# Per-graph hand-over between layers, a second side-buffer group in layer 0, and new orders for the first groups

**Profiler page.** The page is one execution under the profiler, slowest core; times in us unless marked ns, Lnnn a source line. Parts: engine busy times, 40 slices in busy tenths (PEclk is TensorE's granted clock), DMA queues, the critical chain, the costliest instruction groups (busy, mean ns, idle before and its releaser), DMA issues.

```text
span 494.8 us, 10178 instructions
## 1 busy us (share of the span) xinstructions
PE 471.4 (95%) x3086; PEld 404.3 (82%) x3086; DVE 431.4 (87%) x1335; ACT 432.2 (87%) x1023; POOL 362.7 (73%) x446
## 2 busy tenths in 40 slices
PE   7869887999999999999999999999999999999986
PEld 6757685889898989888888989898888888778775
DVE  7688789989999999999999999999989987976644
ACT  2898879899999999999999999999999898887742
POOL 6954768887877979788888879797885967663431
PEclk9898999999999999999999999999999999999999
DMA  6992000000000000000000000000000000000001
GB/s 170 248 290 61 1 1 3 1 1 1 3 23 2 23 1 23 1 24 1 10 13 3 23 1 24 0 23 2 23 1 24 2 23 0 24 1 21 14 8 44
DMA packets 20635, 14.37 MB, mean 29 GB/s; under 512 B 2656, under 2 KB 17760, under 8 KB 20576
## 3 DMA queue, kind: packets, MB, share of 16 engines
q1 hardware_dynamic: 19728, 13.41, 9.9%
q10 hardware_dynamic: 848, 0.23, 0.2%
HBM read 9.44 MB, written 4.19 MB: 28 GB/s over the span
## 4 chain that ended last, share of the span: by engine, by line
PE 80%; DVE 9%; ACT 5%; issue 3%; POOL 2%; DVEq 0%; POOLq 0%
PE ps_side L2672 8%; PE ps_row L2535 5%; PE ps_row L2561 5%; PE ps_side L2678 4%; PE ps_side L2680 4%; PE ps_side L2679 4%; PE ps_z L2678 4%; PE ps_z L2680 4%; PE ps_z L2679 4%; PE ps_side L2535 4%; PE ps_row L2647 3%; PE ps_L L2640 3%; PE ps_row L2657 2%; PE ps_L L2535 2%; PE ps_hn L2678 2%
## 5 line engine op out<-in xcount | busy, mean ns | idle before, releaser
L427 POOL TENSOR_TENSOR diff<-hTf,gate_r 128x512 f32<-128x512 f32 x48 | 64.1, 1344 | 26.7 <-ACT gate_r L894 26.7
L793 ACT ACTIVATE prob_L<-prob_L,negm_L 128x128 f32<-128x128 f32 x188 | 73.0, 399 | 0.5 <-DVE negm_L L1676 0.5
L411 POOL TENSOR_TENSOR rstd_L<-veps_L,minus_half 128x4 f32<-128x4 f32 x63 | 68.3, 1084 | 5.2
L432 POOL TENSOR_TENSOR hT_lo<-hTf,hT_hi 128x512 fp32r<-128x512 f32 x32 | 42.3, 1321 | 36.1 <-ACT hT_hi L900 35.9
L1631 DVE SCALAR_TENSOR_TENSOR xn_L<-x_sb,stats_L,rstd_L 128x128 f32<-128x128 f32 x192 | 58.4, 368 | 9.7 <-ACT hN L852 3.9
L2672 PE MATMUL ps_side<-adj_sb,hN 128*128 128x128 f32 x384 | 51.5, 277 | 0.3 <-ACT hN L906 0.3
L2672 PEld LDWEIGHTS ps_side<-adj_sb,hN 128*128 128x128 f32 x384 | 48.0, 191 | 3.7 <-ACT hN L906 1.2
L456 POOL TENSOR_SCALAR mask_L<-adj_sb 128x512 bf16<-128x512 int32 x31 | 47.7, 1538 | 1.6 <-ACT adj_sb L915 1.6
L1619 DVE BATCH_NORM_STATS2 stats_L<-x_sb 128x6 f32<-128x256 f32 x126 | 47.5, 421 | 0.9
L1726 DVE TENSOR_TENSOR ag_lo<-ps_side,ag_hi 128x512 fp32r<-128x512 f32 x48 | 32.6, 680 | 11.1 <-ACT ag_hi L867 11.0
L1747 DVE SCALAR_TENSOR_TENSOR gate_z<-gate_z,diff 128x512 f32<-128x512 f32 x48 | 33.8, 705 | 8.5 <-POOL diff L427 8.3
(11 more groups left out here) (242 smaller groups left out, 1561.1 us busy)
## 6 DMA issues: line engine op xcount, KB each, us to landing
out_dram<-x_sb SPq DMA_DIRECT2D x16, 256.0 KB, 2.3
x_sb<-in_x_dram SPq DMA_DIRECT2D x1, 768.0 KB, 7.8
adj_sb<-in_adj_dram SPq DMA_DIRECT2D x1, 768.0 KB, 6.6
x_sb<-in_x_dram SPq DMA_DIRECT2D x2, 256.0 KB, 4.5
adj_sb<-in_adj_dram SPq DMA_DIRECT2D x2, 256.0 KB, 4.9
w_ih_sb<-in_L_gnn_w_ih_dram SPq DMA_DIRECT2D x1, 192.0 KB, 4.6
w_hh_sb<-in_L_gnn_w_hh_dram SPq DMA_DIRECT2D x1, 192.0 KB, 4.7
w_l_sb<-in_L_gnn_weight_dram SPq DMA_DIRECT2D x1, 192.0 KB, 3.7
```

The lines of the kernel that those rows point to most:

```text
L411: nc.gpsimd.tensor_tensor(rstd[u][:, :], veps[u][:, :], minus_half[:, :], ALU.pow).then_inc(rstd_done[s], 1)
L427: nc.gpsimd.tensor_tensor(diff[k][:, :], hTf[k][:, :], gate_r[k][:, :], ALU.subtract).then_inc(diff_done[k], 1)
L432: nc.gpsimd.tensor_tensor(hT_lo[k + 1][:, :], hTf[k + 1][:, :], hT_hi[k + 1][:, :].bitcast(F32), ALU.subtract).then_inc(new_hT_lo[k], 1)
L793: last = nc.scalar.activation(part(prob[u], b), part(prob[u], b), ACT.Exp, bias=negm[u][:, b:b + 1], scale=-1.0, accum_out=psum_row[u][:, ...
```

**Timings so far.**

- time, median of 3 (lowest to highest): 497.51 us (496.29 to 497.89)
- time of the profiled execution: 496.87 us
- its span in the profile: 494.8 us
- busy: TensorE (PE): 471.4 us (95%)
- busy: VectorE (DVE): 431.4 us (87%)
- busy: ScalarE (ACT): 432.2 us (87%)
- busy: GpSimd (POOL): 362.7 us (73%)
- mean granted TensorE clock: 0.993
- chain that ended last: PE 80%, DVE 9%, ACT 5%, issue 3%, POOL 2%

**Reference program.**

```python
h = relu(layernorm(x)); x = x + L0(h, adj)   # attention, softmax, elu, projection han_w
h = relu(layernorm(x)); x = x + L1(h, adj)   # relation scores h*a_rel*h^T + cos(time), softmax, mix
h = relu(layernorm(x)); x = x + L2(h, adj)   # projection, attention, softmax, mix
h = relu(layernorm(x)); x = x + L3(h, adj)   # three GRU steps
# a GRU step: m = h @ weight[i]; aggr = A^T m; gates from w_ih @ aggr and w_hh @ h
# r, z = sigmoid(...); n = tanh(i_n + r*h_n); h = (1-z)*n + z*h
```

**Change tried.** Hand-over by graph: the semaphores of the normalised tile, of the leaky step, of the exponentials and of the attention's addition are raised after each of the four graphs, and their readers wait for the graph they need where they go graph by graph. `SIDE` becomes (1, 3), so layer 0 of group 3 works in the side buffers too. `weight_products()` stands later in TensorE's order, `neighbour_sum(1, 0)` waits for layer 0 of group 3, and the orders of the first groups are new on all engines. In the steady part and at the end, single neighbours change places (about one to three pairs for each engine and group). No arithmetic is changed; 24 of the 64 `keep_clock_up` matmuls, those on `ps_mix`, are gone, and 40 remain.

```diff
-        SIDE = (1,)
+        SIDE = (1, 3)
...
+        def graphs_of(g):
+            return GB * (g + 1)
...
 # ScalarE
             def exponentials(s, g):
-                act.wait_ge(leaky_done[s], g + 1)
                 u = of(s, g)
                 for b in range(GB):
-                    last = nc.scalar.activation(part(prob[u], b), part(prob[u], b), ACT.Exp,
+                    act.wait_ge(leaky_done[s], GB * g + b + 1)
+                    nc.scalar.activation(part(prob[u], b), part(prob[u], b), ACT.Exp,
...
-                last.then_inc(prob_done[s], 1)
+                        .then_inc(prob_done[s], 1)
...
 # VectorE
             def norm_stats(s, g):
...
-                    dve.wait_ge(layer_done[before], g + 1)
+                    if before == "L0":
+                        dve.wait_ge(layer_done["L0"], g + 1)
...
                 for b in range(0, GB, 2):
+                    if s in ("L2", "L3"):
+                        dve.wait_ge(layer_done[before], GB * g + b + 2)
...
             def inverse_sum(s, g):
-                dve.wait_ge(prob_done[s], g + 1)
+                dve.wait_ge(prob_done[s], graphs_of(g))
 # normalise, leaky and add_attention: then_inc on each of the four instructions, not on the last
...
 # TensorE
-            def transpose_graphs(dst, src, done):
+            def transpose_graphs(dst, src, done, written=None, before=0):
                 for b in range(GB):
+                    if written is not None:
+                        pe.wait_ge(written, before + b + 1)
                     last = nc.tensor.transpose(part(dst, b), part(src, b), ident[:, :])
...
             def open_layer(s, g):
...
+                if s == "L2":
+                    wait_from(pe, hT_hi1_done, g)
+                    transpose_graphs(ps[u], xn[u], xT_in_psum[s], xn_done["L2"], GB * g)
...
             def prob_transposed(s, g):
-                pe.wait_ge(prob_done[s], g + 1)
-                transpose_graphs(ps[s], prob[s], probT_in_psum[s])
+                pe.wait_ge(leaky_done[s], graphs_of(g))
+                transpose_graphs(ps[s], prob[s], probT_in_psum[s], prob_done[s], GB * g)
...
 # TensorE's order in the fill
-            keep_clock_up(4, ps_mix, (layer_done["L0"], 1))
+            open_layer("L0", 3)
             mix("L1", 0, xn["L1"])
             mix_0(2)
-            weight_products()
+            project("L0", 3, (values_copied["L0"], 2))
+            pieces_transposed("L0", 3)
+            open_layer("L1", 1)
+            scores_0(3)
+            open_layer("L2", 0)
+            scores_1(1)
+            project("L2", 0, (values_copied["L0"], 2))
             han_projection(2)
-            keep_clock_up(2, ps_mix)
-            open_layer("L0", 3)
-            open_layer("L1", 1)
-            open_layer("L2", 0)
-            project("L0", 3, (values_copied["L0"], 2))
-            scores_1(1)
-            project("L2", 0, (values_copied["L0"], 3))
...
+            project("L0", 4, (values_copied["L2"], 0))
...
+            weight_products()
...
-            neighbour_sum(1, 0, (layer_done["L0"], 1))
+            neighbour_sum(1, 0, (layer_done["L0"], 3))
```

More of the change, by code:

```diff
@@ L504, in _ @@
             score_pieces_0(2)
-            attention_mask("L0", 2)
+            attention_mask("L0", 3)
+            residual_and_bias(1)
+            rsqrt("L0", 3)
             attention_mask("L1", 1)
+            rsqrt("L1", 1)
+            score_pieces_0(3)
+            rsqrt("L2", 0)
+            attention_mask("L2", 0)
             residual_and_bias(2)
[L508 to L512, removed]
             score_pieces_2(0)
@@ L940, in _ @@
             sum_above_one(0)
+            exponentials("L0", 1)
             relu_transposed("L0", 2)
-            exponentials("L0", 1)
+            layer_1_input(0)
             copy_values_0(2)
-            layer_1_input(0)
             relation_transposed(0)
+            copy_pieces("L0", 2)
             elu_negative(1)
             elu_exp(1)
-            copy_pieces("L0", 2)
             relu_part("L1", 0)
             relu_part("L0", 2)
-            edges_in_place(0)
             exponentials("L1", 0)
@@ L954, in _ @@
             copy_prob("L1", 0)
+            relu_transposed("L0", 3)
             sum_above_one(1)
             elu_negative(2)
+            copy_values_0(3)
+            layer_1_input(1)
             elu_exp(2)
             sum_above_one(2)
-            layer_1_input(1)
-            relu_transposed("L0", 3)
+            copy_pieces("L0", 3)
             relation_transposed(1)
+            relu_part("L0", 3)
             relu_transposed("L2", 0)
-            copy_values_0(3)
+            exponentials("L0", 3)
+            copy_values(0)
             relu_part("L1", 1)
-            copy_values(0)
-            copy_pieces("L0", 3)
+            edges_in_place(0)
             exponentials("L1", 1)
             copy_pieces("L2", 0)
-            relu_part("L0", 3)
+            elu_negative(3)
             copy_prob("L1", 1)
             relu_part("L2", 0)
-            exponentials("L0", 3)
+            elu_exp(3)
             exponentials("L2", 0)
+            relu_transposed("L0", 4)
+            copy_prob("L2", 0)
             layer_1_input(2)
-            copy_prob("L2", 0)
             relation_transposed(2)
-            elu_negative(3)
-            elu_exp(3)
+            sum_above_one(3)
             relu_part("L1", 2)
-            sum_above_one(3)
+            copy_values_0(4)
             open_nodes(0)
             exponentials("L1", 2)
-            relu_transposed("L0", 4)
             open_state(0)
             open_state_hi(0)
+            sum_hi(1, 0)
             copy_prob("L1", 2)
-            copy_values_0(4)
             relu_transposed("L2", 1)
-            sum_hi(1, 0)
-            copy_pieces("L0", 4)
             copy_values(1)
             edges_in_place(1)
+            copy_pieces("L0", 4)
             add_hidden_bias(1, 0)
             relu_part("L0", 4)
+            layer_1_input(3)
             reset_gate(1, 0)
-            layer_1_input(3)
+            exponentials("L0", 4)
             copy_pieces("L2", 1)
-            exponentials("L0", 4)
             update_gate(1, 0)
@@ L1009, in _ @@
             new_nodes(1, 0)
+            new_hi(1, 0)
             exponentials("L1", 3)
             relu_transposed("L0", 5)
+            copy_prob("L1", 3)
             sum_hi(2, 0)
-            copy_prob("L1", 3)
+            add_hidden_bias(2, 0)
+            edges_in_place(2)
             copy_values_0(5)
             open_nodes(1)
-            add_hidden_bias(2, 0)
+            reset_gate(2, 0)
+            layer_1_input(4)
             open_state(1)
-            reset_gate(2, 0)
             open_state_hi(1)
             copy_pieces("L0", 5)
-            layer_1_input(4)
             update_gate(2, 0)
@@ L1028, in _ @@
             exponentials("L0", 5)
+            reset_gate(1, 1)
             add_hidden_bias(1, 1)
-            reset_gate(1, 1)
+            copy_pieces("L2", 2)
+            relation_transposed(4)
+            update_gate(1, 1)
+            new_nodes(2, 0)
             new_hi(2, 0)
[L1032 to L1035, removed]
             relu_part("L2", 2)
@@ L1038, in _ @@
             sum_hi(3, 0)
+            candidate(1, 1)
             elu_exp(5)
+            relu_part("L1", 4)
             exponentials("L2", 2)
-            update_gate(1, 1)
+            new_hi(1, 1)
+            copy_prob("L2", 2)
             add_hidden_bias(3, 0)
[L1043 to L1046, removed]
             reset_gate(3, 0)
@@ L1054, in _ @@
             candidate(3, 0)
+            update_gate(3, 0)
+            open_nodes(2)
             add_hidden_bias(2, 1)
-            open_nodes(2)
             copy_values_0(6)
@@ L1060, in _ @@
             open_state_hi(2)
+            layer_1_input(5)
+            relu_transposed("L2", 3)
             sum_hi(1, 2)
-            relu_transposed("L2", 3)
+            candidate(2, 1)
             copy_pieces("L0", 6)
-            candidate(2, 1)
             update_gate(2, 1)
             copy_values(3)
-            layer_1_input(5)
+            add_hidden_bias(1, 2)
             relu_part("L0", 6)
-            add_hidden_bias(1, 2)
             new_hi(2, 1)
@@ L1574, in _ @@
             new_nodes(1, 15)
+            add_hidden_bias(3, 14)
             sum_hi(2, 15)
+            candidate(3, 14)
             add_hidden_bias(2, 15)
+            reset_gate(2, 15)
             update_gate(3, 14)
-            reset_gate(2, 15)
-            candidate(3, 14)
             candidate(2, 15)
@@ L1719, in add_attention @@
                     xg = graph(x_sb, g, b)
-                    last = nc.vector.scalar_tensor_tensor(xg, part(ps[s], b), rinv[s][:, b:b + 1],
-                                                          xg, ALU.mult, ALU.add)
-                last.then_inc(layer_done[s], 1)
+                    nc.vector.scalar_tensor_tensor(xg, part(ps[s], b), rinv[s][:, b:b + 1],
```

(109 more changed lines are left out.)

223 lines of the change are left out of this document (107 added, 116 removed).

**Forecast.** It took TensorE to bound the kernel from about 90 us and hand-overs between VectorE, ScalarE and TensorE to bound the fill. Terms of -2 - 2 + 0.5 + 0.5 = -3 us gave 494.5 us, range 490.5 to 498.5 us.

**Effect.** Change in run time: -0.68%.

The changed kernel takes 493.31 us (median of 6, 492.59 to 494.42) against 496.57 us for the kernel before on the same chip: ratio 0.9932, 95% interval 0.9917 to 0.9948, that is 3.3 us or 0.7% faster. The profiled execution took 493.44 us with a span of 491.3 us.

A forecast was written before the change was run, and what follows sets the result against it.

The forecast's parts named there:

- the steady part keeps its pace: From about 90 us on, TensorE shows no idle time and loses no work, so the change can win only in the fill.
- waits and signals by graph in the steady part: Added waits and signals for each graph should cost little, being satisfied by then: 0.5 us allowed in all.
- The strongest way to the other side: Signals load VectorE and ScalarE, or some 200 waits at 20 ns cost 4 us: about 499 us; slower by over 0.3%: 0.18.
- the hand-over by graph brings 2 us: Fill, first group's attention layers: earlier exponentials and transposes save about 1.4 us per layer, 2 us in all, part already hidden.
- the sum of overlaps: Per attention layer of the first group: 0.9 us from exponentials after the first leaky step, 0.5 us from transposes by graph.
- layer 0 of group 3 in the side buffers: Fill: moved forward, it uses idle TensorE and ScalarE time, gaining 2 us at most.
- the later weight folding: Fill: folding moved behind layer 0 of group 3 costs 0.5 us, as the first GRU step needs it.
- the time that can be won: Fill, 40 to 90 us: 7.7 us TensorE idle plus 7.3 us unused matmuls, a 15 us pool, mostly not to be had.
- the total of 3 us: Whole kernel: the forecast gain, giving 494.5 us; chance of faster by over 0.3%: 0.62.

**Why the prediction was right in its number and wrong in half of its reasons.**

The main cause of the measured 3.3 us: the fill before the first GRU step became 3.4 us shorter (the first neighbour sum, TensorE's first product of a GRU step, starts at 65.2 us instead of 68.6 us), and two parts of the change are enough for it. The time encoding (the Sin on ScalarE) put ahead of the first exponentials, alone in the old kernel, took 3.0 us off (ratio 0.9940); the hand-over by graph alone took 2.1 us off (0.9958); the two together 4.1 us (0.9918). The full change, with 0.9932, is no better than these two. Both parts work by shorter waits and by a TensorE clock that falls less: among executions with a mean granted clock of 0.998 or more the three kernels are 2.1, 1.1 and 3.2 us below the kernel before.

- That the steady part keeps its pace, as no work of TensorE is removed and its engine has no idle time: right. From the first to the last neighbour sum it is 413.5 us before and 413.4 us after.
- That waits and signals by graph in the steady part cost 0.5 us: a small overestimate. The pace shows no cost (413.3 us with the hand-over by graph alone), and the normalisation's instructions take 368 ns with a signal each as without. The strongest way to the other side, 20 ns at each added wait or 4 us in all, a price that stood on no row, is refuted by the equal pace. The Trainium skill, page "VectorE: DVE Perf Modes", section "The DRAIN you can't avoid", has it that a semaphore after each VectorE operation takes no more time than one after the last; the trace agrees, with those 368 ns.
- That the hand-over by graph brings 2 us: right in size, 2.1 us measured with it alone. The reason was half of it. The overlap of transposes and exponentials is there: TensorE waited 0.65 instead of 1.71 us for layer 1's first probabilities, and the mix behind them began 0.41 us earlier. But that mix also took 1.16 instead of 1.71 us, as the granted clock from 36 to 41 us was 1.00 instead of 0.66, and among executions with a clock of 0.998 or more the gain is 1.1 us. That the sum of overlaps came out at 2 us is in part luck.
- That layer 0 of group 3 in the side buffers brings up to 2 us and the later weight folding costs 0.5 us of it: this is the step that failed. With these two alone in the old orders the kernel was 2.6 us slower (499.26 us, ratio 1.0053), and TensorE then waited 2.07 us for layer 0 of group 2 where it had folded weights, and 1.18 us for group 3 before folding them. Together with all the other new orders they made no measurable difference to the time of a kernel that had the two winning parts. Which of the two loses, and what starting group 3 earlier brings by itself, was not run.
- That the 24 unused matmuls belong to the time that can be won, 15 us with the idle time: wrong, though no term of the sum rested on it. A kernel with the two winning parts that keeps all 64 unused matmuls of the fill (26 more stand at the end of both kernels) is as fast as the full change. In the full change TensorE waited 2.24 us, up to 42.35 us, for group 3's score pieces, and the granted clock then fell to 0.50 from 44 to 48 us. With 11 unused matmuls on a free bank there the clock stayed at 1.00 and the first neighbour sum came 1.9 us earlier; the time went from 493.31 to 492.58 us, with overlapping intervals.
- What the prediction left out: the place of the time encoding in ScalarE's order. The old order loaded function tables at 14.1, 17.6 and 19.3 us, 1.28 us each; the new one needs two loads fewer. Alone this moved the first mix of layer 0 by only 0.65 us, but TensorE waited less, the granted clock in the trace was 1.00 at 20 us (0.51 before) and from 36 to 41 us (0.66 before), and the lead grew to 2.0 us and then 2.9 us. That the shorter waits kept the clock up fits these traces and was not tested by itself. The Trainium skill, page "ScalarE: Activation LUTs", section "What ACT_TABLE_LOAD costs", gives 1283 ns for a load, which the trace agrees with, and some 1.4 us of draining with it; by that, as an estimate from the page, two loads would be 5.3 us. The trace shows no such part: the instruction before the load ends at 14.09 us, the load starts at 14.11 us and the first exponential at 15.41 us, so the measured 1.3 us decides.

So the total of 3 us was met by luck, by errors that cancel: 3.0 us left out on one side, and on the other 2 us of side buffers that did not show, what the two winning parts share, and a clock that fell at 42 us. The new orders and the hand-over by graph also depend on each other, which a sum of terms can't show: with the new orders but waits by group the kernel took 499.04 us, 5.7 us more than the full change, while in the old orders the hand-over by graph is worth 2.1 us. In the traces 2.1 us of that loss come behind the first neighbour sum (415.5 instead of 413.4 us to the last one).

Only in part settled: how much of the early time encoding's 3.0 us is table loads and how much is the clock, as no run removed the loads with the clock held up. Executions of equal clock put the clock's share at about 1 us: at 0.998 or more the median is 493.90 us with this edit and 495.95 us without. The swap of single neighbours in the steady part was not run alone; with the hand-over by graph the pace is equal, with waits by group it was 2.1 us longer.

**What to carry to other kernels.**

When a diff moves steps in an engine's order, look at which function tables ScalarE needs on both sides of the moved step: taking two loads of 1.28 us out of the fill took 3.0 us off, with the clock's part in it, where the whole rewrite took 3.3 us. A short wait in a fill can cost more than its length if TensorE's clock falls behind it, so read the granted clock in short stretches and not only the idle time, compare executions of equal mean clock before giving a part its price, and do not count unused matmuls as time to be won until the clock has been seen without them. A finer hand-over and a tighter order should be priced together, since the tighter order can need the finer hand-over merely not to lose.

**What the runs showed of the hardware that was not expected.**

- The same kernel gets a different clock from one execution to the next. The kernel before had a mean granted clock of 0.989 in 15 of 37 executions, with 497.4 to 497.9 us, and of 1.000 in four, with 494.9 to 495.4 us: 2.5 us apart, as much as one part of this change is worth.
- The granted clock fell to 0.50 for at least 4 us behind a wait of TensorE of 2.24 us in the full change, and to 0.51 around 20 us in the kernel before behind waits of 1.22 and 0.50 us. At that level five 128x128 float32 matmuls (ten instructions) took 2.44 us, where they took 1.33 us at full clock.
- With one mix starting 0.65 us earlier, TensorE's clock was 1.00 instead of 0.51 from 20 to 22.5 us, and the lead was 1.98 us some 17 us later. With the hand-over by graph alone, where those two waits stayed (1.22 and 0.51 us), the clock there was 0.50; with both parts, where the first wait was gone, it was 1.00. That such small shifts decide over the clock fits these four traces and was not tested by itself.
- A semaphore signal at each of four instructions instead of at the last one, on VectorE and ScalarE, cost no time that the traces show, also where both are busy for 96 of 100 us: 368 ns for an instruction of the normalisation with and without it, and 398 against 399 ns for an exponential.
